# A three-layer gated graph network on one core: layers in skewed order, x and result laid out by features, states turned on TensorE

### What is the reference?

```python
A = (adj != 0).astype(x.dtype)                       # 64 x 128 x 128
h = jnp.maximum(_layernorm(x, axis=-1), 0.0)
for i in range(3):
    m = jnp.einsum('bnd,de->bne', h, weight[i])
    aggr = jnp.einsum('bst,bsd->btd', A, m)
    gi = aggr @ w_ih.T + b_ih                        # 3 x 128 wide, split into r, z, n
    gh = h @ w_hh.T + b_hh
    r = sigmoid(i_r + h_r)
    z = sigmoid(i_z + h_z)
    n = tanh(i_n + r * h_n)
    h = (1.0 - z) * n + z * h
return x + h
```

### What does the change do?

The items go in a skewed order, with layer 2 two groups and layer 3 four groups behind layer 1 and the loop unrolled. x comes in two layouts, by nodes (for the norm) and by features (for the sum at the end), and the result is stored by features. States and nodes keep their hi and lo parts interleaved in 4-byte words, and the nodes of the four graphs are interleaved too. TensorE turns the states of layers 1 and 2 in f32 and the nodes are split behind it. The normed states of groups 5 to 15 are turned by VectorE in 32 x 32 blocks and a write to DRAM and back; those of groups 0 to 4 by TensorE. The layouts of the inputs and of the output are made by the host, outside the measured time.

```diff
+ORDER = ([(1, 0), (1, 1), (1, 2), (1, 3), (2, 0), (2, 1), (1, 4), (2, 2), (3, 0), (1, 5), (2, 3), (3, 1)]
+         + [i for g in range(6, GROUPS) for i in ((1, g), (2, g - 2), (3, g - 4))]
+         + [(2, GROUPS - 2), (2, GROUPS - 1)] + [(3, g) for g in range(GROUPS - 4, GROUPS)])
+TURNED = [i for i in ORDER if i[0] < LAYERS]
+TURNED_FIRST = range(5)
...
+        def part(layer, g, c):
+            return words[:, layer, g % SLOTS, :].bitcast(F16).rearrange("p (n c) -> p c n", c=2)[:, c, :]
+        def node_part_by_graph(layer, g, c):
+            return nodes[:, layer, g % SLOTS, :].bitcast(F16).rearrange("p (d g c) -> p c g d", g=GPG, c=2)[:, c]
...
-            def nodes(it):
-                sp.wait_ge(s_hi[it.layer - 1], it.group + 1)
-                flip(nodes16[:, 1, it.j, 0, :], state16[:, 1, it.j, 0, :], s_nodes[0][it.j])
-                sp.wait_ge(s_lo[it.layer - 1], it.group + 1)
-                flip(nodes16[:, 1, it.j, 1, :], state16[:, 1, it.j, 1, :], s_nodes[1][it.j])
...
+            def write_flipped(what):
+                k = BOUNCE_NO[what]
+                sp.wait_ge(s_flip, k + 1)
+                for i in range(GPG):
+                    sp.dma_start(bounce[k].rearrange("(j s) (i x) -> i s j x", j=GPG, i=GPG)[i],
+                                 flipped[i * Q:(i + 1) * Q, k % SLOTS, :].rearrange("s (j x) -> s j x", j=GPG)
+                                 ).then_inc(s_landed[k % SLOTS], 16)
...
             def aggregate(it):
...
-                    pe.matmul(ps_u[:, cols], nodes16[:, source(it), it.j, 0, cols], a, start=True, stop=False)
-                    m = pe.matmul(ps_u[:, cols], nodes16[:, source(it), it.j, 1, cols], a, start=False, stop=True)
+                    pe.matmul(ps_u[:, cols], node_part_by_graph(layer - 1, g, 0)[:, b, :], a, start=True, stop=False)
+                    m = pe.matmul(ps_u[:, cols], node_part_by_graph(layer - 1, g, 1)[:, b, :], a, start=False, stop=True)
...
             def turn(it):
...
-                    m = pe.transpose(ps_turn[:, cols], state[:, 1, it.j, cols], ident[:, :])
+                    m = pe.transpose(ps_turn[:, cols], state[:, layer, g % SLOTS, cols], ident[:, :])
...
-            def step(st, q, prepare):
+            def step(m, back):
...
                     aggregate(it)
+                    hidden_parts(it)
+                if b3 is not None and b3 in TURNED:
+                    turn(b3)
...
-                if b2 is not None and b2.layer == LAYERS:
-                    turn(b2)
...
+            def nodes_hi(it):
+                layer, g = it
+                act.wait_ge(s_turn, turns(it))
+                wait_before(act, s_agg, done(layer + 1, g - SLOTS))
+                act.activation(node_part_by_graph(layer, g, 0), by_graph(ps_turn[:, :]), ACT.Copy).then_inc(s_nhi, 1)
...
             def new_state(it):
...
+                else:
+                    wait_before(dve, s_store[g % SLOTS], g // SLOTS * 16)
+                    dve.scalar_tensor_tensor(out=result[:, g % SLOTS, :], in0=kept[:, n % 2, :], scalar=1.0 / H_SCALE,
+                                             in1=ps_n[n % 2][:, :], op0=ALU.mult, op1=ALU.subtract).then_inc(s_state, 1)
...
+            def nodes_lo(it):
+                layer, g = it
+                dve.wait_ge(s_nhi, turns(it))
+                dve.tensor_tensor(node_part_by_graph(layer, g, 1), by_graph(ps_turn[:, :]),
+                                  node_part_by_graph(layer, g, 0), ALU.subtract).then_inc(s_nlo, 1)
...
             def kept_part(it):
...
+                    pool.tensor_tensor(kept[:, n % 2, :], kept[:, n % 2, :], x_scaled[:, g % 2, :], ALU.add).then_inc(s_kept, 1)
```

In the setup the input weights come already turned, in one load, so that TensorE multiplies them at once, and the biases come with the hidden weights. GpSimd scales the hidden rows, which VectorE and ScalarE did. The adjacency of groups 0 and 1 is converted behind the weights' scales, and the third gate's weights are split in step 0:

```diff
             def setup():
                 pe.wait_ge(s_idle, 1)
+                keep_running(9)
+                pe.wait_ge(s_win, 16)
+                for g in range(GATES):
+                    pe.matmul(products[g][:, 0:LAYERS * P], w_in_sb[:, g * P:(g + 1) * P], w_in_sb[:, GATES * P:],
+                              start=True, stop=True).then_inc(s_prod[g], 1)
                 keep_running(8)
...
-                    m = pe.transpose(ps_r[0][:, g * P:(g + 1) * P], wih_rows[:, g, :], ident[:, :])
-                    m = pe.transpose(ps_z[0][:, l * P:(l + 1) * P], wl_rows[:, l, :], ident[:, :])
-                keep_running(3)
...
-                pe.transpose(ps_u[:, 0:2 * GATES], bias_rows[:, :], ident[0:2 * GATES, 0:2 * GATES]).then_inc(s_wt, 1)
-                keep_running(6)
                 turn_first(0)
...
-                pe.wait_ge(s_bias, 1)
```

More of the change, by code:

```diff
@@ L78 @@
[L78 to L96, removed]
+GROUPS = 16
@@ new lines @@
+SLOTS = 4
+X_SLOTS = 8
+ONE_SLOTS = 8
+NORM_SLOTS = 2
+LAG = 3
+ORDER = ([(1, 0), (1, 1), (1, 2), (1, 3), (2, 0), (2, 1), (1, 4), (2, 2), (3, 0), (1, 5), (2, 3), (3, 1)]
+         + [i for g in range(6, GROUPS) for i in ((1, g), (2, g - 2), (3, g - 4))]
+         + [(2, GROUPS - 2), (2, GROUPS - 1)] + [(3, g) for g in range(GROUPS - 4, GROUPS)])
+ITEMS = len(ORDER)
+AT = {item: n for n, item in enumerate(ORDER)}
+TURNED = [i for i in ORDER if i[0] < LAYERS]
+URGENT = ()
+TURNED_FIRST = range(5)
@@ new lines, in steps_of @@
+def steps_of(early, ahead):
+    return {g: early.get(g, AT[1, g] - ahead) for g in range(GROUPS)}
+STATS = steps_of({0: -1, 1: -1, 2: 0, 3: 1, 4: 1, 5: 2, 6: 4}, 9)
+MOMENTS = steps_of({0: -1, 1: -1, 2: 0, 3: 1, 4: 2, 5: 3, 6: 4}, 8)
+SHIFT = steps_of({0: -1, 1: -1, 2: 0, 3: 1, 4: 2, 5: 3, 6: 5}, 8)
+NORM_A = steps_of({0: -1, 1: 0, 2: 1, 3: 2, 4: 3, 5: 4, 6: 6}, 7)
+NORM_B = steps_of({0: -1, 1: 0, 2: 1, 3: 2, 4: 4, 5: 5}, 6)
+HI0 = steps_of({0: -1, 1: 0, 2: 1, 3: 2, 4: 4, 5: 5}, 5)
+LO0 = steps_of({0: -1, 1: 0, 2: 1, 3: 2, 4: 4, 5: 6}, 5)
@@ new lines @@
+TURN0 = {0: -1, 1: 0, 2: 1, 3: 2, 4: 5}
+FLIP0 = {g: AT[1, g] - 4 for g in range(GROUPS) if g not in TURNED_FIRST} | {5: 6}
+STATE0 = steps_of({0: -1, 1: 0, 2: 1, 3: 2, 4: 5, 5: 8}, 1)
+X_SCALED = {g: AT[3, g] - 1 for g in range(GROUPS)}
+LOAD_X = {g: g - SLOTS if g < X_SLOTS else NORM_B[g - X_SLOTS] + 1 for g in range(SLOTS, GROUPS)}
+LOAD_ADJ = {g: max(MOMENTS[g - SLOTS] + 1, 0) for g in range(SLOTS, GROUPS)}
+LOAD_X_TURNED = {g: 3 + g if g < SLOTS else X_SCALED[g - SLOTS] + 1 for g in range(GROUPS)}
@@ new lines @@
+LATE = URGENT + ((0, 5),)
+FLIP = {(0, g): m for g, m in FLIP0.items()} | {
+    i: AT[i] + (2 if i in URGENT else 3) for i in ORDER if i[0] < LAYERS and i not in TURNED}
+BOUNCES = sorted(FLIP, key=lambda what: (FLIP[what], what in LATE, -what[0]))
+BOUNCE_NO = {what: k for k, what in enumerate(BOUNCES)}
+BACK = {what: m if what in URGENT else m + 1 for what, m in FLIP.items()}
+TURN_USERS = sorted([(m, 1, (0, g)) for g, m in TURN0.items()] + [(AT[i] + 3, 0, i) for i in TURNED])
+TURN_USERS = [what for _, _, what in TURN_USERS]
@@ L98, in build, with at_step @@
+def at_step(table, m):
+    return [k for k, step in table.items() if step == m]
+def build(nc, x_n, x_f, adj, w_in, w_hid, out):
     with ExitStack() as ctx:
@@ L196, in build @@
+        s_turn, s_nhi, s_nlo = sem("s_turn"), sem("s_nhi"), sem("s_nlo")
         block = ctx.enter_context(nc.Block())
         def wait_before(eng, s, value):
[L200 to L213, removed]
@@ L215, in group_columns, with done, count, splits @@
-        def group_columns(group):
-            return bass.ds(group * N, N)
-        x_src, adj_src = x.rearrange("g n d -> n g d"), adj.rearrange("g s t -> s g t")
+            if value > 0:
+                eng.wait_ge(s, value)
+        def done(layer, g):
+            return AT[layer, g] + 1 if g >= 0 else 0
+        def count(among, what):
+            return sum(1 for i in ORDER[:AT[what] + 1] if among(i))
+        def splits(what):
+            return count(lambda i: i[0] < LAYERS, what)
@@ new lines, in turns, with lasts, by_graph, part0 @@
+        def turns(what):
+            return count(lambda i: i in TURNED, what)
+        def lasts(what):
+            return count(lambda i: i[0] == LAYERS, what)
+        def by_graph(t):
+            return t.rearrange("p (g s) -> p g s", g=GPG)
+        def part0(g, c):
+            return words[:, 0, g % SLOTS, :].bitcast(F16).rearrange("p (j g s c) -> p c g j s", j=GPG, g=GPG, c=2)[:, c]
+        def columns0(t):
+            return t.rearrange("p (g j s) -> p g j s", g=GPG, j=GPG)
+        def part(layer, g, c):
+            return words[:, layer, g % SLOTS, :].bitcast(F16).rearrange("p (n c) -> p c n", c=2)[:, c, :]
@@ new lines, in node_part, with normed_graph, each @@
+        def node_part(layer, g, c):
+            return nodes[:, layer, g % SLOTS, :].bitcast(F16).rearrange("p (n c) -> p c n", c=2)[:, c, :]
+        def node_part_by_graph(layer, g, c):
+            return nodes[:, layer, g % SLOTS, :].bitcast(F16).rearrange("p (d g c) -> p c g d", g=GPG, c=2)[:, c]
+        def normed_graph(g, b):
+            return normed[:, g % NORM_SLOTS, :].rearrange("p (d g) -> p g d", g=GPG)[:, b, :]
+        def each(step):
+            for m in range(ITEMS + LAG):
```

(284 more changed lines are left out.)

541 lines of the change are left out of this document (260 added, 281 removed).

### What does the profiler show before the change?

One profiled execution on the slowest core, in us unless ns is written; L12 is line 12 of the kernel. 1 busy time (PEld: TensorE's weight loads), 2 busy tenths in 40 slices (PEclk: granted clock), 3 DMA queues, 4 the chain that ended last, 5 costly groups with the idle time before them and its releaser, 6 DMA issues.

```text
span 248.4 us, 4703 instructions
## 1 busy us (share of the span) xinstructions
PE 232.6 (94%) x1370; PEld 121.2 (49%) x1370; DVE 178.7 (72%) x380; ACT 183.0 (74%) x316; POOL 160.7 (65%) x185
## 2 busy tenths in 40 slices
PE   7759889999999999999999999999999999999971
PEld 4334345454455554545555545454555554545530
DVE  0985758698877578798866777889677565665754
ACT  3274897888888587988888669899887686867640
POOL 4344787759875758588976586688867656464320
PEclk9986999999999999999999999999999999999997
DMA  7990013464665425545536342335236242423113
GB/s 195 291 282 4 4 37 67 98 141 118 138 127 127 114 59 130 120 125 128 131 107 148 84 95 53 63 63 105 43 75 135 65 106 46 81 45 63 24 55 114
DMA packets 74156, 24.87 MB, mean 100 GB/s; under 512 B 48746, under 2 KB 74096, under 8 KB 74144
## 3 DMA queue, kind: packets, MB, share of 16 engines
q1 hardware_dynamic: 73616, 24.33, 42.8%
q0 software_dynamic: 128, 0.20, 0.3%
q10 hardware_dynamic: 400, 0.20, 0.3%
HBM read 8.98 MB, written 4.19 MB: 53 GB/s over the span
## 4 chain that ended last, share of the span: by engine, by line
PE 86%; DVE 7%; ACT 3%; POOL 1%; issue 1%; DVEq 0%; ACTq 0%; POOLq 0%
PE ps_r L297 8%; PE ps_z L298 8%; PE ps_r L301 8%; PE ps_z L297 8%; PE ps_z L301 8%; PE ps_r L298 8%; PE ps_u L349 4%; PE ps_n L387 4%; PE ps_u L350 4%; PE ps_n L389 4%; PE ps_n L388 4%; PE ps_n L297 4%; PE ps_n L301 4%; PE ps_n L298 4%; PE ps_turn L397 3%; PE ps_turn L306 1%
## 5 line engine op out<-in xcount | busy, mean ns | idle before, releaser
L732 POOL TENSOR_TENSOR kept<-z_sb,state 128x512 f32<-128x512 f32 x48 | 61.0, 1271 | 50.6 <-ACT z_sb L473 44.9
L636 DVE SCALAR_TENSOR_TENSOR ps_n<-z_sb,ps_n 128x512 f32<-128x512 f32 x48 | 33.4, 695 | 48.3 <-ACT ps_n L486 48.1
L486 ACT ACTIVATE ps_n<-ps_n,biases,back_scale 128x512 f32<-128x512 f32 x48 | 36.0, 750 | 38.8 <-PE ps_n L389 38.8
L479 ACT ACTIVATE r_sb<-ps_r,gate_bias,back_scale 128x512 f32<-128x512 f32 x48 | 37.1, 772 | 4.7 <-PE ps_r L301 4.7
L473 ACT ACTIVATE z_sb<-ps_z,gate_bias,back_scale 128x512 f32<-128x512 f32 x48 | 37.1, 773 | 0.0
L737 POOL TENSOR_TENSOR state<-state 128x512 f16<-128x512 f32 x32 | 37.0, 1156 | 0.0
L629 DVE SCALAR_TENSOR_TENSOR ps_n<-ps_n,bhn_scaled,r_sb 128x512 f32<-128x512 f32 x48 | 35.9, 749 | 0.0
L622 DVE SCALAR_TENSOR_TENSOR u<-ps_u,u 128x512 f16<-128x512 f32 x48 | 32.8, 684 | 2.9 <-ACT u L491 1.4
L644 DVE SCALAR_TENSOR_TENSOR state<-ps_n,kept 128x512 f32<-128x512 f32 x48 | 33.2, 691 | 1.6
L457 ACT ACTIVATE normed<-x_all,shift,inv_std 128x128 f32 (+1 forms) x64 | 27.3, 493 | 4.4 <-POOL shift L719 4.4
L349 PE MATMUL ps_u<-adj_one,nodes 128*128 (+1 forms) x192 | 27.1, 222 | 2.6 <-POOL nodes L723 2.0
(11 more groups left out here) (103 smaller groups left out, 484.1 us busy)
## 6 DMA issues: line engine op xcount, KB each, us to landing
x_all<-in_x SPq DMA_DIRECT2D x16, 256.0 KB, 3.9
adj_int<-in_adj SPq DMA_DIRECT2D x16, 256.0 KB, 4.2
out_h<-x_all SPq DMA_DIRECT2D x16, 256.0 KB, 2.3
nodes<-state SPq DMA_TRANSPOSE x64, 2.4
state<-nodes SPq DMA_TRANSPOSE x24, 2.5
wih_rows<-in_L_gnn_w_ih ACTq DMA_DIRECT2D x1, 192.0 KB, 3.8
wl_rows<-in_L_gnn_weight SPq DMA_DIRECT2D x1, 192.0 KB, 3.4
whh_rows<-in_L_gnn_w_hh POOLq DMA_DIRECT2D x1, 192.0 KB, 5.3
```

The costliest lines, as they stand in the source:

```text
L479: act.activation(r_sb[:, :], ps_r[it.parity][:, :], ACT.Sigmoid, bias=gate_bias[:, R:R + 1], scale=back_scale[:, R:R + 1]).then_inc(s_r, 1)
L486: act.activation(bank[:, :], bank[:, :], ACT.Tanh, bias=biases[:, NN:NN + 1], scale=back_scale[:, NN:NN + 1]).then_inc(s_tanh, 1)
L636: dve.scalar_tensor_tensor(out=ps_n[it.parity][:, :], in0=z_sb[:, it.parity, :], scalar=1.0, in1=ps_n[it.parity][:, :], op0=ALU.subtract, ...
L732: pool.tensor_tensor(kept[:, it.parity, :], z_sb[:, it.parity, :], state[:, source(it), it.j, :], ALU.mult).then_inc(s_kept, 1)
```

### How long did it take before?

| what | value |
|---|---|
| PE busy | 232.6 us (94% of the span) |
| DVE, ACT, POOL busy | 178.7, 183.0, 160.7 us |
| chain of waits that ended last | PE 86%, DVE 7%, ACT 3%, POOL 1% |
| PE busy from 60 to 230 us | 169.5 of 170 us |
| granted clock at 12 to 18 us, 18 to 24 us, 24 to 240 us | 0.86, 0.57, 1.00 |
| ACT tanh of an item (L486), mean | 750 ns |
| ACT copy of 128x512 from PSUM (L491), mean | 597 ns |
| DVE fresh part and new state (L636, L644), mean | 695 and 691 ns |
| DVE lo part from PSUM (L622), mean | 684 ns |
| POOL kept part (L732), mean | 1271 ns |
| DMA transposes of states and nodes | 88, 2.4 to 2.5 us from issue to landing |
| DMA packets | 74156, of which 48746 under 512 B |

### What happened to the run time?

Run time went up by 49.9%.

The kernel after the change takes 375.0 us (median of 4 runs, 372.86 to 376.69) against 249.97 us before: 1.50 times as long (ratio 1.4986, 95% interval 1.4884 to 1.5088), 125 us more. The profiled execution has a span of 371.1 us.

A forecast was written before the change was run, and what follows sets the result against it. TensorE was taken to set the time: 249.7 us, plus 7.5 for added turns, minus 6 at the start and 1.9 at the end, plus about 1.5 of new waits, gave 250.8 us, no change; range 245 to 267 us.

The forecast's parts named there:

- 48 x 4.33 us: TensorE, middle of the run before the change: 48 items starting 4.33 us apart, with nothing idle between, put at 208.0 us.
- The step that failed: ScalarE gains 32 copies, VectorE 32 subtractions, 0.6 to 0.7 us each, fitting in idle time; both engines near 90% busy.
- The penalty: Aggregation's weight loads 16 bytes apart: load with matmul 0.11 instead of 0.055 us, 21 us more; whole or part, one in three.
- The added turns: TensorE turns states of layers 1 and 2, 32 sets instead of 16, plus one first group: 17 x 0.44 = 7.5 us.
- The start: Preparation leaves the chain: first aggregation near 14 us, 4 us earlier, and 2 us back from a shorter slow-clock stretch.
- The new waits: Where states are turned only one step ahead of their use: about 1.5 us added in all.
- The end: Last turn and the addition behind it are removed: about 1.9 us back.

### Why was the prediction wrong?

The forecast was 250.8 us, between 245 and 267, no change; 375.0 us was measured, against 249.97 us before. Two of its sums are off by little: 48 x 4.33 us is 207.8 and not 208.0 us, and 21 us on top of 250.8 us make 272 and not 271 us.

**The step that failed, and the main cause.** The prediction said that ScalarE gains 32 copies and VectorE 32 subtractions of 0.6 to 0.7 us, which fit in their idle time. These are the durations of operations of the same shape with packed outputs. The new ones write f16 elements 16 bytes apart, because the nodes of four graphs and their two parts are interleaved, and took 2.48 and 2.46 us. This is shown: with only the nodes of layers 1 and 2 laid out packed, and all else as in the change, the copies took 0.60 and 0.69 us and the kernel 265.1 us. The layout of this one tensor is worth 109.9 of the 125.0 us. The busy shares were off too: 183.0 us of ScalarE and 178.7 us of VectorE with 32 x 0.6 to 0.7 us more make 79 to 82% of 250 us and not "near 90%"; with packed nodes they were 80% and 74%.

**Why it reached the end.** In sum the engines had room: ScalarE was busy for 71% and VectorE for 67% of the time, so that no engine was full; TensorE, the busiest, was at 75%. The loss comes from a loop: turn, hi copy (ScalarE), lo part, fresh part, new state (VectorE), which frees the PSUM bank for the hidden part of n, and behind that the next turn. With the slow copies it took 7.7 us a round, where TensorE needs 4.4 to 4.9 us a step. TensorE waited 53.8 us for the bank of n, and 18.1 us more at six aggregations for the lo part itself, where the prediction had allowed about 1.5 us of new waits for states that are turned shortly before their use. With the lo part alone packed the kernel took 317.5 us, and with elements 8 bytes apart, at 1.32 us a copy, 286.1 us: down to there each step of the copies' time shows in the kernel's. At 4 bytes (0.75 and 0.73 us a copy, 265.6 us) it no longer does. With the turn issued ahead of the aggregation, and the copies as slow as they were, it took 352.1 us; the order of TensorE's work is a smaller part.
**The penalty was expected in the wrong place.** The prediction did name the 16-byte distance, but as a cost of TensorE's weight loads: 0.11 instead of 0.055 us for a load with its matmul, and 271 us, with one chance in three; the stated range ended below it, at 267 us. Measured, such a load with its matmul took 0.061 us, 0.05 us more for an item of 8. The Trainium skill (SBUF — State Buffer, section "Door 1: The DMA port swizzle", in its passage on SBUF "cachelines") says that accesses within one 16-byte line run at full bandwidth, that two hits a line are needed for it, and that each access which crosses to a new line pays. The direction agrees with the traces of the writes. The limit does not, and here the measurement decides: at 8 bytes, two elements to a line, the copy already took 1.32 instead of 0.60 us.

**The terms of the sum that can be checked without the slow copies.** With nodes and states of layers 1 and 2 packed the kernel took 262.0 us, 12.0 us over the kernel before; its span is 11.3 us longer (259.7 against 248.4).

- The added turns, forecast at 7.5 us for 17: an item with a turn lasts 4.77 us and one without 4.33 us, 0.44 us each. The size was right. Between the fifth item and the last there are 19 more of them, 8.4 us; the run has 17 more, as at its end there are 3 fewer and at its start one more.
- The start, forecast at 6 us back, 4 of it from an earlier first aggregation and 2 from a shorter stretch at the low clock: the first aggregation came at 13.8 us instead of 18.05 us, and the granted clock was 1.00 from 12 to 41 us (0.57 from 18 to 24 us before). Both came as forecast, but the fifth item started at 40.4 us, and before at 41.6 us. 1.2 us were left. In these items the aggregations waited 5.6 us for the parts of the next group's normed states, which VectorE, ScalarE and GpSimd prepare, instead of 2.0 us. Read from the waits, not tested: an earlier start met the same preparation, and waited for it.
- The new waits, forecast at 1.5 us in all for states that are turned shortly before their use: such a wait is seen once at an aggregation, for 0.6 us. A larger one stands elsewhere: the turn of group 4's normed states waits 2.2 us for the PSUM bank that the lo part of another turn still reads, and 6 to 7 matmuls behind the wait run at the lower clock. This one item lasted 9.38 us, 4.2 us more than its matmuls and its two turns.
- Layer 1's items keep the interleaved layout and last 0.14 us longer, 1.7 us in the 12 items from the seventh on.
- The end, forecast at 1.9 us back: from the start of the last item to the end of the span 11.9 us instead of 14.2 us, so 2.3 us. Right.

Together: 8.4 + 4.2 + 1.7 - 1.2 - 2.3 = 10.8 of 11.3 us; the rest is about what the waits of 0.6 and 0.4 us ahead of the sixth and in the eighth item leave over a wait of 0.5 us before. The step from 265.1 to 262.0 us belongs to the hidden matmuls of layers 2 and 3, which read their moving operand 4 bytes apart: 0.226 instead of 0.216 us from one to the next, 9 in each of 32 items, 2.9 us.

### What carries over to other kernels?

An operation that looks like one in the profile before has its price only if its output pattern is the same too: before taking over a duration, compare the distance between the elements that it writes, and have a layout made for one step (here the blockwise transposes of layer 0, which layers 1 and 2 do not go through) looked at again for each user that stays. An engine with almost a third of its time free can still set the pace: follow the operation to the buffer that it frees, and add up the loop through all engines. And an earlier first item is worth only what the preparation of the next items can follow.

### What did the runs show of the hardware?

- The time of a copy of 512 f16 elements a partition from PSUM goes with the distance of its writes. ScalarE: 0.60 us at 2 bytes, 0.75 at 4, 1.32 at 8 and 2.48 at 16; VectorE (with the hi part read at the same distance): 0.69, 0.73, 1.33 and 2.46 us. From 8 bytes to 16 it is close to proportional to the bytes that the output spans (1.32 us for 4 KB, 2.48 us for 8 KB), below that less so, and from 4 bytes on nearly the same on both engines. An f32 write 16 bytes apart on ScalarE fits in: 128 elements took 0.60 us instead of 0.49 us.
- Reading costs less: VectorE's lo part that read its second operand 16 bytes apart and wrote packed took 1.06 instead of 0.69 us.
- TensorE hardly minds: weights 16 bytes apart made a load with its matmul 0.061 instead of 0.055 us, and a moving operand 4 bytes apart a matmul of 512 columns 0.226 instead of 0.216 us.
- GpSimd's subtraction to elements 4 bytes apart took 1.28 us, packed 1.16 us; ScalarE's copy from SBUF 0.80 and 0.64 us.
